# A decoder layer on one core: direct state recurrence, steps moved between engines, ScalarE grouped by function, a reciprocal on VectorE

### Which function is being tuned?

```python
for x of shape (8, 256, 512), per batch:
mixer:  h = rmsnorm(x); xp = bitlinear(h, W_in)               # int8 activations, ternary weights
        xc = depthwise_conv4(xp)                                # 1024 channels
        dt = clip(softplus(bitlinear(xc, W_dt)), 0.001, 1)
        b, c = clip(bitlinear(xc, W_x), -5, 5)
        alpha = exp(clip(dt * A, -10, 0)); prefix = cumprod(alpha)
        y = prefix * cumsum(dt * b / shift(prefix)) * tanh(c)   # non-finite values become 0
        x = layernorm(x + x + bitlinear(silu(y), W_out))
average: k = x, v = context: y_t = sum of exp(w * age + k) * v / sum of exp(w * age + k)
        (decay w, bonus u for the newest step); x = layernorm(x + y)
ffn:    x = layernorm(x + fp4(ternary2(gelu(ternary1(x)))))     # 512 -> 2048 -> 512
```

### Which lines change?

The state becomes one recurrence h = (h + dt b) alpha, in one scan. A second scan carries the largest of |h|, a third the running product, and one pass compares the two into a mask, by which GpSimd multiplies the state. The exponent is clamped after the exponential. The first tap and the hidden scaling go from GpSimd to ScalarE. The doubling of the residual is dropped: the output's scale is halved and the normalisation takes EPS / 4. The average's denominator is inverted by a reciprocal, and the average is formed, on VectorE. ScalarE's body takes functions of one kind one after the other.

```diff
@@ GpSimd @@
-                for m in range(4 * half, 4 * half + 4):
-                    if m % 2 == 0:
-                        wait_apart(pool, pool_held, xp_done, b, m // 2 + 1)
-                    if m == 0:
-                        wait_apart(pool, pool_held, xq_done, b - 1)
-                    g.tensor_scalar(xc[:, m], xp[:, m, 0:T], pcol("cw", TAPS * m), pcol("cb", m),
-                                    ALU.mult, ALU.add).then_inc(tap0_done.sem, 1)
...
-                wait_apart(pool, pool_held, hh_done, b, q + 1)
+                wait(pool, hh_done, b, q + 1)
                 o = slice(2 * (q % 2), 2 * (q % 2) + 2)
-                g.tensor_scalar(h[:, o], h[:, o], hscale, 0.0, ALU.mult, ALU.add).then_inc(hs2_done.sem, 1)
-                wait(pool, hs2_done, b, q + 1)
                 g.tensor_tensor(hl[:, o], h[:, o], hh[:, o], ALU.subtract).then_inc(hl_done.sem, 1)
...
-            def average(b):
-                wait(pool, rd_done, b)
-                wait(pool, num_done, b)
-                g.tensor_tensor(ekv, ekv, ek, ALU.mult).then_inc(q_done.sem, 1)
-                wait_apart(pool, pool_held, q_done, b)
-                g.tensor_copy(ekv[:, :, 0:1], v[:, :, 0:1]).then_inc(y0_done.sem, 1)
-            def residual(b):
-                wait_apart(pool, pool_held, xr_in, b)
-                g.tensor_scalar(xr, xr, 2.0, 0.0, ALU.mult, ALU.add).then_inc(xr2_done.sem, 1)
-            def rsqrt(b, ready, mv, rs, mid, done):
+            def rsqrt(b, ready, mv, rs, mid, done, eps):
                 wait_apart(pool, pool_held, ready, b)
-                g.tensor_scalar(rs, mv[:, :, 1], 1.0, EPS, ALU.mult, ALU.add).then_inc(mid.sem, 1)
+                g.tensor_scalar(rs, mv[:, :, 1], 1.0, eps, ALU.mult, ALU.add).then_inc(mid.sem, 1)
                 wait(pool, mid, b)
                 g.tensor_tensor(rs, rs, cst[:, 2:4], ALU.pow).then_inc(done.sem, 1)
...
+                rsqrt(b, ag1_done, mv1, rs1, v1_done, rs1_done, EPS / 4)
...
                 at(mixer_rsqrt, b)
                 at(state, b + 1, 0)
+                at(state, b + 1, 1)
                 at(values, b)
-                at(state, b + 1, 1)
...
@@ ScalarE @@
+                        wait(act, xq_done, b - 1)
+                    s.activation(xc[:, m], xp[:, m, 0:T], ACT.Identity, scale=pcol("cw", TAPS * m), bias=pcol("cb", m)).then_inc(tap0_done.sem, 1)
                     s.activation(z[:, m], xp[:, m, 1:1 + T], ACT.Identity, scale=pcol("cw", TAPS * m + 1)).then_inc(tapm_done.sem, 1)
...
-            def softplus(b, half):
+            def softplus_exp(b, half):
                 t = z[:, 4 * half:4 * half + 4]
                 wait(act, zc_done, b, half + 1)
                 s.activation(t, t, ACT.Exp).then_inc(ez_done.sem, 1)
+            def softplus_log(b, half):
+                t = z[:, 4 * half:4 * half + 4]
                 wait(act, ez_done, b, half + 1)
                 s.activation(t, t, ACT.Ln, bias=1.0).then_inc(dt_done.sem, 1)
+            def softplus(b, half):
+                softplus_exp(b, half)
+                softplus_log(b, half)
             def alpha(b, half):
-                c = slice(4 * half, 4 * half + 4)
-                wait(act, da_done, b, 4 * half + 4)
-                s.activation(rp[:, c, 1:T + 1], al[:, c], ACT.Exp, scale=-1.0).then_inc(ra_done.sem, 1)
-                s.activation(al[:, c], al[:, c], ACT.Exp).then_inc(al_done.sem, 1)
+                wait(act, dt_done, b, half + 1)
+                if half == 0:
+                    wait(act, hs_done, b - 1)
+                for m in range(4 * half, 4 * half + 4):
+                    s.activation(al[:, m], z[:, m], ACT.Exp, scale=neg_a[:, m:m + 1]).then_inc(al_done.sem, 1)
...
                 c = slice(4 * half, 4 * half + 4)
-                wait(act, gs_done, b, 4 * half + 4)
-                s.activation(fl[:, c], u[:, c], ACT.Abs).then_inc(ab_done.sem, 1)
+                wait(act, h_done, b, 4 * half + 4)
+                wait(act, pm_done, b - 1)
+                s.activation(ah[:, c], u[:, c], ACT.Abs, scale=0.5).then_inc(ab_done.sem, 1)
...
-            def denominator(b):
-                wait(act, den_done, b)
-                s.activation(ek, ek, ACT.Ln).then_inc(ln_done.sem, 1)
-                wait(act, ln_done, b)
-                s.activation(ek, ek, ACT.Exp, scale=-1.0).then_inc(rd_done.sem, 1)
...
-                s.activation(hh[:, o:o + 2], h[:, o:o + 2], ACT.Identity, scale=hscale).then_inc(hh_done.sem, 1)
+                s.activation(h[:, o:o + 2], h[:, o:o + 2], ACT.Identity, scale=hscale).then_inc(hs2_done.sem, 1)
+                wait(act, hs2_done, b, q + 1)
+                s.activation(hh[:, o:o + 2], h[:, o:o + 2], ACT.Copy).then_inc(hh_done.sem, 1)
...
-                at(softplus, b + 1, 0)
+                at(softplus_exp, b + 1, 0)
                 at(x_squares, b + 2)
-                at(softplus, b + 1, 1)
+                at(softplus_exp, b + 1, 1)
+                at(softplus_log, b + 1, 0)
+                at(softplus_log, b + 1, 1)
+                at(alpha, b + 1, 0)
+                at(alpha, b + 1, 1)
                 at(x2_high, b - 1)
                 at(gelu, b - 1, 0)
-                at(alpha, b + 1, 0)
-                at(alpha, b + 1, 1)
                 at(gelu, b - 1, 1)
+                at(sum_abs, b + 1, 0)
                 at(gelu, b - 1, 2)
-                at(sum_abs, b + 1, 0)
+                at(sum_abs, b + 1, 1)
                 at(gelu, b - 1, 3)
                 at(x_transposed, b + 2)
-                at(sum_abs, b + 1, 1)
                 at(conv_tap, b + 2, 0)
                 at(conv_tap, b + 2, 1)
                 at(gelu, b - 1, 4)
...
                 at(gelu, b - 1, 6)
                 at(gelu, b - 1, 7)
                 at(tanh, b + 1)
+                at(silu, b + 1, 0)
+                at(silu, b + 1, 1)
                 at(keys, b)
-                at(silu, b + 1, 0)
                 at(row_scales, b + 2)
-                at(denominator, b)
-                at(silu, b + 1, 1)
...
@@ VectorE @@
-            def dt_a(b, half):
-                if half == 0:
-                    wait(dve, hs_done, b - 1)
+            def decay(b, half):
+                s = al[:, 4 * half:4 * half + 4]
+                wait(dve, al_done, b, 4 * half + 4)
+                t.tensor_scalar(s, s, ALPHA_LEAST, None, ALU.max).then_inc(ac_done.sem, 1)
+            oneb = cst[:, 1:2].broadcast_to([P, T])
+            def recurrence(b, half):
+                wait(dve, u_done, b, half + 1)
+                wait(dve, ac_done, b, half + 1)
                 for m in range(4 * half, 4 * half + 4):
-                    wait(dve, dt_done, b, half + 1)
-                    t.tensor_scalar(al[:, m], z[:, m], cap[:, m:m + 1], neg_a[:, m:m + 1], ALU.min, ALU.mult)\
-                        .then_inc(da_done.sem, 1)
-            capb = cst[:, 0:1].broadcast_to([P, T])
-            oneb = cst[:, 1:2].broadcast_to([P, T])
-            def inverse_prefix(b, half):
+                    t.tensor_tensor_scan(u[:, m], u[:, m], al[:, m], initial=0.0, op0=ALU.add, op1=ALU.mult).then_inc(h_done.sem, 1)
+            def largest(b, half):
+                wait(dve, ab_done, b, half + 1)
                 for m in range(4 * half, 4 * half + 4):
-                    wait(dve, ra_done, b, half + 1)
-                    r = rp[:, m, 1:T + 1]
-                    t.tensor_tensor_scan(r, r, capb, initial=1.0 / SHIFT, op0=ALU.mult, op1=ALU.min).then_inc(rp_done.sem, 1)
-            def running_sum(b, half):
-                wait(dve, rp_done, b, 4 * half + 4)
-                wait(dve, u_done, b, half + 1)
-                s = u[:, 4 * half:4 * half + 4]
-                t.tensor_tensor(s, s, rp[:, 4 * half:4 * half + 4, 0:T], ALU.mult).then_inc(g_done.sem, 1)
+                    t.tensor_tensor_scan(ah[:, m], al[:, m], ah[:, m], initial=0.0, op0=ALU.mult, op1=ALU.max)\
+                        .then_inc(mx_abs_done.sem, 1)
+            def prefix(b, half):
                 for m in range(4 * half, 4 * half + 4):
-                    wait(dve, g_done, b, half + 1)
-                    t.tensor_tensor_scan(u[:, m], oneb, u[:, m], initial=0.0, op0=ALU.mult, op1=ALU.add).then_inc(gs_done.sem, 1)
-            def prefix(b, half):
-                s = fl[:, 4 * half:4 * half + 4]
-                wait(dve, ab_done, b, half + 1)
-                t.tensor_scalar(s, s, G_LIMIT, None, ALU.is_lt).then_inc(fl_done.sem, 1)
-                for m in range(4 * half, 4 * half + 4):
-                    wait(dve, fl_done, b, half + 1)
-                    t.tensor_tensor_scan(al[:, m], al[:, m], fl[:, m], initial=SHIFT, op0=ALU.mult, op1=ALU.mult)\
-                        .then_inc(pp_done.sem, 1)
-                s = al[:, 4 * half:4 * half + 4]
+                    wait(dve, mx_abs_done, b, m + 1)
+                    t.tensor_tensor_scan(al[:, m], al[:, m], oneb, initial=P_START, op0=ALU.mult, op1=ALU.mult).then_inc(pp_done.sem, 1)
```

(115 more changed lines are left out.)

### What does the profiler show before the change?

One profiled execution on the slowest core, in us unless ns is written; L12 is line 12 of the kernel. 1 busy time (PEld: TensorE's weight loads), 2 busy tenths in 40 slices (PEclk: granted clock), 3 DMA queues, 4 the chain that ended last, 5 costly groups with the idle time before them and its releaser, 6 DMA issues.

```text
span 1187.7 us, 11701 instructions
## 1 busy us (share of the span) xinstructions
PE 614.3 (52%) x3826; PEld 426.4 (36%) x3834; DVE 975.3 (82%) x1381; ACT 567.9 (48%) x732; POOL 447.2 (38%) x375
## 2 busy tenths in 40 slices
PE   0314511336157755784587368836784676392900
PEld 0103310224046424552465146514552553252600
DVE  1877899798999899989998999899989987815055
ACT  7696271471255436443645355525551655443433
POOL 1400122211534544464445533653464246351411
PEclk9956765768568877897798679867996888695955
DMA  9404130010002000200020002000000100104025
GB/s 363 186 0 178 53 142 0 1 53 1 0 1 72 1 18 1 71 2 18 1 71 1 18 1 71 0 18 21 33 0 18 53 1 18 54 1 177 1 95 205
DMA packets 18396, 59.84 MB, mean 50 GB/s; under 512 B 1712, under 2 KB 1712, under 8 KB 15280
## 3 DMA queue, kind: packets, MB, share of 16 engines
q1 hardware_dynamic: 18352, 59.29, 13.5%
HBM read 46.70 MB, written 12.58 MB: 50 GB/s over the span
## 4 chain that ended last, share of the span: by engine, by line
DVE 56%; PE 18%; issue 12%; ACT 7%; POOL 4%; DMA 1%; DVEq 0%; SPq 0%; ACTq 0%; POOLq 0%
PE big L1373 5%; DVE work L992 5%; DVE work L1039 4%; PE pair L1487 4%; DVE work L1064 4%; PE hid L1477 3%; ACT work L617 3%; DVE work L1147 3%; DVE work L1053 2%; DVE work L1045 2%; DVE work L1023 2%; PE two L1436 2%; DVE work L1073 2%; DVE work L1083 2%; DVE work L1091 2%
## 5 line engine op out<-in xcount | busy, mean ns | idle before, releaser
L1373 PE MATMUL big<-work,w_dt 128*128 128x256 bf16 x512 | 94.3, 371 | 115.6 <-DVE work L1023 80.0
L496 POOL TENSOR_SCALAR work<-work,sc 128x512 f32<-128x512 f32 x64 | 63.8, 996 | 205.8 <-ACT work L762 205.4
L1373 PE MATMUL big<-work,w_x 128*128 128x256 bf16 x1024 | 131.0, 292 | 14.2 <-issue 10.2
L1477 PE MATMUL hid<-work,w_late 128*128 128x256 f16 x1024 | 124.6, 277 | 5.7 <-DVE work L1181 2.8
L1487 PE MATMUL pair<-w_late,work 128*128 128x512 f16 x512 | 125.0, 391 | 3.7 <-POOL work L498 3.7
L1373 PEld LDWEIGHTS big<-work,w_x 128*128 128x128 fp8e4 x1024 | 106.9, 105 | 36.1 <-issue 17.4
L1373 PEld LDWEIGHTS big<-work,w_dt 128*128 128x128 fp8e4 x512 | 66.6, 132 | 145.4 <-issue 121.6
L1477 PEld LDWEIGHTS hid<-work,w_late 128*128 128x128 f16 x1024 | 101.0, 99 | 29.1 <-ACT work L754 4.0
L754 ACT ACTIVATE work<-hid,pk,sc 128x256 f32<-128x256 f32 x128 | 70.4, 563 | 60.8 <-PE hid L1477 58.4
L992 DVE SCALAR_TENSOR_TENSOR work<-work,pk 128x256 f32<-128x256 f32 x128 | 83.0, 717 | 1.0 <-POOL work L474 1.0
L498 POOL TENSOR_TENSOR work<-work 128x512 f16<-128x512 f32 x64 | 79.1, 1236 | 5.3
(11 more groups left out here) (195 smaller groups left out, 1595.6 us busy)
## 6 DMA issues: line engine op xcount, KB each, us to landing
work<-x SPq DMA_DIRECT2D x16, 512.0 KB, 5.6
work<-w SPq DMA_DIRECT2D x8, 1024.0 KB, 4.8
work<-wx SPq DMA_DIRECT2D x7, 1024.0 KB, 23.7
w_late<-wdt SPq DMA_DIRECT2D x4, 1024.0 KB, 14.0
work<-ctxt SPq DMA_DIRECT2D x8, 512.0 KB, 4.1
x_dram<-work SPq DMA_DIRECT2D x8, 512.0 KB, 3.0
y_dram<-work SPq DMA_DIRECT2D x16, 256.0 KB, 2.0
work<-x_dram SPq DMA_DIRECT2D x8, 512.0 KB, 5.9
```

The costliest lines, as they stand in the source:

```text
L496: g.tensor_scalar(h[:, o], h[:, o], hscale, 0.0, ALU.mult, ALU.add).then_inc(hs2_done.sem, 1)
L1373: last = t.matmul(big[use % NB][:, j], w[:, k, n0 + j * P:n0 + (j + 1) * P], rhs[:, k], start=(k == 0), stop=(k == kn - 1))
L1477: last = t.matmul(hid[i][:], w1v[:, k, m * P:(m + 1) * P], part_[:, k], start=(k == 0 and n == 0), stop=(k == KD - 1 and n == 1))
```

### What were the times without the change?

| of the profiled execution | |
|---|---|
| its time, and its span | 1189.47 us, 1187.7 us |
| VectorE (DVE) busy | 975.3 us, 82% |
| TensorE (PE) busy | 614.3 us, 52% |
| ScalarE (ACT) busy | 567.9 us, 48% |
| GpSimd (POOL) busy | 447.2 us, 38% |
| hidden scaling on GpSimd, L496 | 64 of 996 ns |
| first tap on GpSimd, L468 | 64 of 659 ns |
| average's product on GpSimd, L510, in one batch | 2.36 us |
| residual doubling on GpSimd, L518, in one batch | 1.48 us |
| taps on VectorE, L992 | 128 of 717 ns |
| the same form in the average, L1151, in two batches | 8 of 470 ns |

### What was expected?

VectorE was taken to bound the kernel (busy 105.7 of 113 us a batch); -7 + 1.5 + 2 = -3.5 us a batch, about 28 us over eight, gave 1158 us, range 1120 to 1195 us.

### Did it help?

Slower: a run takes 2.1% more time than it did.

The changed kernel takes 1213.53 us (median of 4 runs, 1209.98 to 1213.71) beside 1187.24 us for the kernel before: a ratio of 1.0212, 95% interval 1.0187 to 1.0236. It is 26 us slower, where 28 us faster was forecast.

The account below looks back on a forecast made before the run.

Parts of the forecast that it names:

- VectorE's instructions, net: VectorE's own instruction time per batch: dropped multiplications against added average multiplication and 6.3 us reciprocal, growing by 1.5 us.
- interference from GpSimd: VectorE instructions slowed by GpSimd: GpSimd loses some 17 of 54 us, giving VectorE 7 us a batch back.
- VectorE's waits: From last mask to the average's scans: about 11 us of chain over 9 us of VectorE work, 2 us waiting.
- the dropped multiplications: On VectorE per batch: eight of dt by the decay (3.6 us) and two of 128x1024 (2.4 us) go.
- the denominator's scans: Scans of the average's denominator on VectorE: 2 us a batch expected back from less GpSimd interference.
- the state's scans: Scans of the state on VectorE: 2 us a batch expected back from less GpSimd interference.
- the taps and the quantiser: VectorE's taps and quantiser: as an estimate, 3 us a batch of what they lose to GpSimd comes back.
- the chain of state, SiLU, keys and values: Last mask to average's scans: two GpSimd products, SiLU, table load, keys, another product; about 11 us.
- strongest way to a slower time: Reciprocal costs 6.3 us, interference only moves to other instructions: each batch grows 3 us, kernel 1,210 us; slower 0.17.

### Why was the prediction wrong?

**The main cause is the reciprocal on VectorE.** It takes 6,553 ns for 128x1024, once in each of eight batches, 52.4 us in all, on the engine that bounds the kernel. With the inversion alone put back on ScalarE the kernel took 1159.39 us in place of 1213.53; with the reciprocal and the average's product alone put into the kernel before, that one took 1241.11 us in place of 1188.09. All the rest of the change is worth about 29 us (1159.39 against 1188.09), so the net is a loss of some 26 us. On ScalarE the logarithm, a table load and the exponential took 3.4 us beside VectorE's numerator, and cost VectorE nothing.

The prediction had this size right: it took 6 ns an element from reciprocals of 2 and 8 elements (166 and 202 ns) and wrote 6.3 us. The long form gives (6553 - 166) / 1022 = 6.25 ns an element, against 1.2 ns for a product of the same size (1,226 ns for 1024). The Trainium skill, "VectorE: DVE Perf Modes" (First, the fixed hardware budget), says that the reciprocal is an iterative divide with a repeat count of 8. This trace fits that: an element of it takes 5.2 times as long as one of the product.

The terms were judged like this, a batch:

| term | forecast, us | measured, us |
|---|---|---|
| VectorE's instructions, net | +1.5 | +1.8 |
| interference from GpSimd | -7 | -3.9 |
| VectorE's waits | +2 | +5.5 |
| sum | -3.5 | +3.4 |

**Instructions: nearly right.** Reciprocal, product and copy are 7.95 us (6.55 + 1.23 + 0.17); the dropped multiplications (3.0 us by the view and 2.4 us) and the shorter clamp (1.3 us for 2.0) are 6.1 us. The prediction had 3.6 us for the first of these, eight times the mean, where neighbours overlap, and neither the copy nor the clamp. One of the two passes that the clamp replaces ran beside GpSimd; counted as interference, its 0.7 us moves from this row to the next.

**Interference: the step that failed first.** The prediction counted GpSimd's busy time as if all of it slowed VectorE alike: 17 us less there, 7 us back here, of which 2 us in the denominator's scans, 2 us in the state's scans and 3 us in the taps and the quantiser. GpSimd did lose 15.9 us a batch (54.57 to 38.67). VectorE's other work became 3.9 us shorter only (the fall of 2.05 us, plus the 1.85 us that the instructions added). The places that the prediction named gave next to nothing together: the denominator's scans gave 2.2 us back (4.58 to 2.42) and the quantiser 2.0 (4.54 to 2.55), but the state's scans took 0.7 us more (18.0 to 18.7) and the taps 3.3 us more (10.0 to 13.3). What came back, came in places that it had not named, above all the scaling of the products (9.5 to 6.2 us) and the convolution's small scale instructions (4.2 to 0.7 us).

What was taken away were mostly one-input scalings. The first tap's share, 4.4 us in this batch, lay where VectorE waited for TensorE or read its results, in instructions that are as long without it (0.75 us in both kernels), so its going relieved nothing. In the kernel before:

```profile
751.15 1.10 POOL L468 TENSOR_SCALAR work<-work,pk 128x256 f32<-128x256 f32 x2 [0.34 <-DVE work L981]
...
753.81 0.75 DVE L1129 SCALAR_TENSOR_TENSOR work<-two,sm,work 128x512 f32<-128x512 f32 x1 [1.04 <-PE two L1436]
...
754.67 2.17 POOL L468 TENSOR_SCALAR work<-work,pk 128x256 f32<-128x256 f32 x4
...
756.56 0.75 DVE L1129 SCALAR_TENSOR_TENSOR work<-two,sm,work 128x512 f32<-128x512 f32 x1 [2.00 <-PE two L1436]
```

With the hidden scaling put back on GpSimd, 7.6 us of it cost VectorE 2.15 us, 0.28 us for each. The two-input products of the state stayed, and the first of them (the state by its mask) cost full price: with it cut down to one time step, 4.16 us less of GpSimd gave VectorE 4.12 us back. The second one, in the second half, cost nothing: it ran from 798.47 to 800.88 us, while VectorE waited for TensorE until 801.28.

**And these products changed their victim.** Before, they ran beside the average's scans (four in 4.58 us, now 2.42), the quantiser (two in 4.54 us, now 2.55) and the small scale instructions. The forecast counted on the gain in the scans and the quantiser, and it came, though not because GpSimd had less to do: these products were not among the steps that went. After, the earlier mask sends the first half's products against the second half's taps (eight in 8.29 us, before 5.17) and the second half's against the mixer's normalisation (3.03 us, before 1.00): 5 us given back in another place. The kernel before:

```profile
682.30 2.68 POOL L490 TENSOR_TENSOR work<-work 128x1024 f32<-128x1024 f32 x1
...
682.69 4.58 DVE L1147 TENSOR_TENSOR_SCAN work<-sc,work 128x256 f32<-128x256 f32 x4
...
765.50 5.17 DVE L992 SCALAR_TENSOR_TENSOR work<-work,pk 128x256 f32<-128x256 f32 x8
...
787.36 1.00 DVE L1139 TENSOR_SCALAR work<-work,sm 128x512 f32<-128x512 f32 x2
...
794.21 4.54 DVE L1023 TENSOR_SCALAR work<-work 128x1024 bf16<-128x1024 f32 x2
...
795.41 2.79 POOL L487 TENSOR_TENSOR work<-work 128x1024 f32<-128x1024 f32 x1
```

and the quantiser and the average's scans of the kernel after:

```profile
806.36 2.55 DVE L997 TENSOR_SCALAR work<-work 128x1024 bf16<-128x1024 f32 x2
...
808.83 2.42 DVE L1113 TENSOR_TENSOR_SCAN work<-sc,work 128x256 f32<-128x256 f32 x4
```

The Trainium skill, "SBUF — State Buffer" (Who interferes with whom), says that a VectorE instruction with two SBUF inputs contends with a GpSimd instruction that reads SBUF, and that in the two-port forms the one that comes second waits for the whole instruction. The numbers here agree for the state products: the taps have two inputs, and the normalisation took 2.0 us longer beside a product of 2.58 us; in which form it ran, no row here shows.

**Waits: the step that failed second, with the right sign, the wrong place and size.** The prediction expected 2 us of waiting ahead of the average's scans, for the chain of state, SiLU, keys and values. No such wait is in the trace: the scans start as the quantiser ends, at 808.83 us, and GpSimd's product had ended at 807.76. The chain was as long as forecast (12.0 us from the last mask to that product), but VectorE spent the stretch on the lengthened normalisation and on a wait for TensorE. Instead VectorE waits 5.6 us more for TensorE. Scans and products that had lain between handing work to TensorE and taking its result were dropped or put earlier: ahead of the projection VectorE has four scans (3.4 us) where it had a product and four scans (4.9 us), and the second half's running product now precedes the convolution's scales in place of following them, so that the feed-forward's output is waited for 2.6 us in place of 0.8. So part of the shorter VectorE work turned into waiting. This does not hang on the reciprocal: with the inversion back on ScalarE VectorE idles for 12.6 us a batch, as with it (12.8).

**The other side was told, and its number came out partly by luck.** The prediction's strongest way to a slower time was that the reciprocal costs its 6.3 us while the interference only moves, so that each batch grows by 3 us, to 1,210 us. Measured were 3.44 us and 1213.53 us. The reciprocal's cost was as told. But the interference did not only move: 3.9 us of it went, and the waits grew by 3.5 us more than forecast, which made up for it. This way was given too small a chance, because the certain cost (6.3 us, from two rows) was set against an estimated gain (7 us) whose rows showed slowed instructions, and not which of GpSimd's steps slowed them and whether those would go.

### What carries over to other kernels?

Price a function by its own row before it is moved to the engine that bounds the kernel: two sizes of a small reciprocal were enough to give 6.3 us for the large one, and an engine with spare time did the same in 3.4 us that nobody waited for. Count interference by pairs, which instruction runs beside which, and not by the other engine's busy time; and when a producer moves earlier, look up what its consumer will then run against. Work dropped from a bounding engine shortens the kernel only where another engine's result is not waited for next, so look at what lies behind each instruction that goes.

### What did the runs show of the hardware?

The price of GpSimd's work to VectorE differed with what it was and where it ran: 1.0 us for each us of the state's first two-input product (4.12 for 4.16 us), 0.28 us for each us of the one-input hidden scaling (2.15 for 7.64 us), and nothing for the first tap, which ran beside waits for TensorE. No run here puts a one-input and a two-input step in the same place, so how much of this is the kind of step stays open. Instructions of VectorE that read PSUM were hardly touched: the products' scaling (L1013) took 682 ns a piece in the changed kernel and 677 ns before. The slowing goes both ways: the hidden remainder on GpSimd (L485), 1.16 us where it ran undisturbed, took 1.98 us beside VectorE's mask and taps.
